# Copy order and filler products in a routing stage, and the place of three loads, in a vision-transformer tower

### What is the reference?

```python
# patch stage and window stage
x = layernorm(einsum('bchpwq,dcpq->bhwd', xp, patch_w) + patch_b) + positions
identity = x
x = gelu(x @ ff1_w + ff1_b) @ ff2_w + ff2_b        # y, stored to DRAM
x = sparse_attn(x) + identity                      # reads y
...
# cosine attention, then routing stage
o = einsum('nhlm,nhmd->nhld', attn, v) * head_scale
x = o.transpose(2, 0, 1, 3).reshape(L, N, C) @ out_w.T + out_b    # o is gathered by image, then projected
...
e = gelu(ln(x) @ r_in_w.T + r_in_b)
g = mean(e[:, 1:, :], axis=1, keepdims=True)
f = concatenate([e, broadcast(g)], axis=-1)
h1 = gelu(f @ r_o1_w.T + r_o1_b)
h2 = gelu(h1 @ r_o2_w.T + r_o2_b)
logits = h2 @ r_o3_w.T + r_o3_b
```

### What does the change do?

In the patch stage the three loads of y into `part_xs` are issued by SyncE in the fifth pass of its loop, ahead of the wait for y of that group, and no longer after the last store. In the routing stage ScalarE copies the transposed rows (`znT`) ahead of the gather of the next group (`oT`), and the 8 never-read products of TensorE in the second turn that projects are gone; the 14 of the first stay.

```diff
@@ patch_phase, SyncE
                     if 2 < i + 1 < GROUPS:
                         load_patches(i + 1)
+                    if i == 5:
+                        sp.wait_ge(y_stored, 64)
+                        for j in range(XRING):
+                            sp.dma_start(w["part_xs"][:, j, :, :].bitcast(F32), y_dram[j]).then_inc(w["tok_x_loaded"][j], 16)
                     sp.wait_ge(y_ready, 2 * i)
                     for a in range(2):
                         sp.dma_start(y_dram[2 * (i - 1) + a], yT[:, :, span(a, PART)].bitcast(F32)).then_inc(y_stored, 16)
 
-                sp.wait_ge(y_stored, 64)
-                for j in range(XRING):
-                    sp.dma_start(w["part_xs"][:, j, :, :].bitcast(F32), y_dram[j]).then_inc(w["tok_x_loaded"][j], 16)
                 sp.wait_ge(x1_stored, 16 * GROUPS)
@@ router_phase, TensorE
-                        if g < 2:
-                            stay_warm(pe, w, ps_l, 14 - 6 * g)
+                        if g == 0:
+                            stay_warm(pe, w, ps_l, 14)
@@ router_phase, ScalarE
                 for i in range(TURNS):
+                    g = at(i, L_TURN)
+                    if g is not None:
+                        wait(act, e_mm, g - 1)
+                        wait(act, zn_stored[g % 2], 32 * (g // 2))
+                        for c in range(2):
+                            act.wait_ge(turned, 2 * g + c + 1)
+                            split_high(act, znT[:, g % 2, :, :], ps_t, c).then_inc(zn_high, 1)
                     g = at(i, 0)
                     if g is not None:
                         wait(act, projected, TILES * (g - 1))
...
                                            columns[:, 8 * g:8 * (g + 1), :], ACT.Copy).then_inc(o_ready, 1)
-                    g = at(i, L_TURN)
-                    if g is not None:
-                        wait(act, e_mm, g - 1)
-                        wait(act, zn_stored[g % 2], 32 * (g // 2))
-                        for c in range(2):
-                            act.wait_ge(turned, 2 * g + c + 1)
-                            split_high(act, znT[:, g % 2, :, :], ps_t, c).then_inc(zn_high, 1)
```

### What does the profiler show before the change?

How to read it: one execution, slowest core, us unless ns; L and a number is a source line. 1 busy time by engine, 2 the same in 40 slices (tenths; PEclk the granted TensorE clock), 3 DMA queues, 4 the chain that set the end, 5 groups by cost and what they waited for, 6 DMA issues and landing times. The chain is left out here.

```text
span 1134.6 us, 28217 instructions
## 1 busy us (share of the span) xinstructions
PE 1080.3 (95%) x10569; PEld 910.2 (80%) x10569; DVE 746.7 (66%) x1589; ACT 591.3 (52%) x1070; POOL 498.1 (44%) x703
## 2 busy tenths in 40 slices
PE   8999999899998999998999988987999989999997
PEld 8988898578886888876777776665888878999987
DVE  4767676388885787755777765862888854445533
ACT  0333334278874555645777755753787843332331
POOL 3466646277775321116766641311777741111110
PEclk9999999999999999999999989999999999999999
DMA  8742231223231110100000004761233312222321
GB/s 281 182 150 98 97 139 42 84 71 114 86 99 44 43 55 28 55 29 1 3 3 2 3 3 126 237 226 30 86 101 102 86 44 65 78 58 57 80 63 43
DMA packets 101197, 90.57 MB, mean 80 GB/s; under 512 B 20439, under 2 KB 94746, under 8 KB 100060
## 3 DMA queue, kind: packets, MB, share of 16 engines
q1 hardware_dynamic: 101084, 89.03, 26.3%
HBM read 54.27 MB, written 34.74 MB: 78 GB/s over the span
## 5 line engine op out<-in xcount | busy, mean ns | idle before, releaser
L538 POOL TENSOR_TENSOR patch_hT_low<-patch_hT,patch_hT_high 128x512 fp32r<-128x512 f32 x48 | 65.6, 1387 | 12.8 <-DVE patch_hT_high L587 12.5
L224 PE MATMUL last_ps_f<-weights_fc,last_hT 128*128 128x192 f32 x384 | 67.0, 328 | 0.8 <-ACT last_hT L1995 0.8
L224 PE MATMUL patch_ps_patch<-front_patch_w,patch_raw 128*128 128x192 f32 x384 | 65.1, 326 | 2.0 <-DMA patch_raw<-in_patches 1.9
L224 PEld LDWEIGHTS patch_ps_patch<-front_patch_w,patch_raw 128*128 128x128 f32 x384 | 62.5, 190 | 2.9 <-issue 2.1
L224 PEld LDWEIGHTS last_ps_f<-weights_fc,last_hT 128*128 128x128 f32 x384 | 62.2, 190 | 2.6 <-ACT last_hT L1995 1.7
L1995 ACT ACTIVATE last_hT<-last_ps_h,weights_ffn_shift 128x512 f32<-128x512 f32 x48 | 33.1, 690 | 58.9 <-PE last_ps_h L277 58.9
L2023 POOL TENSOR_TENSOR last_rstd<-last_vare,last_power 128x4 f32<-128x4 f32 x8 | 8.1, 1015 | 121.9 <-DVE last_vare L2056 121.9
L511 ACT ACTIVATE patch_hT<-patch_ps_h,weights_ff_b 128x512 f32<-128x512 f32 x48 | 33.1, 690 | 54.3 <-PE patch_ps_h L277 48.3
L919 POOL TENSOR_TENSOR ffn_probs<-ffn_probs,ffn_rtotal 128x768 f32<-128x768 f32 x32 | 47.1, 1473 | 26.9 <-DVE ffn_rtotal L979 26.8
L919 POOL TENSOR_TENSOR tok_probs<-tok_probs,tok_rtotal 128x768 f32<-128x768 f32 x32 | 47.2, 1473 | 26.5 <-DVE tok_rtotal L979 26.5
L1444 ACT ACTIVATE mlp_hT<-mlp_ps_h,weights_ff_b 128x512 f32<-128x512 f32 x48 | 32.5, 678 | 44.7 <-PE mlp_ps_h L277 44.4
(11 more groups left out here) (327 smaller groups left out, 3377.7 us busy)
## 6 DMA issues: line engine op xcount, KB each, us to landing
patch_raw<-in_patches SPq DMA_DIRECT2D x8, 1536.0 KB, 8.0
scratch_y<-front_yT SPq DMA_DIRECT2D x16, 384.0 KB, 3.2
weights_part_xs<-scratch_y SPq DMA_DIRECT2D x16, 384.0 KB, 3.5
scratch_zn<-router_znT SPq DMA_DIRECT2D x16, 384.0 KB, 3.8
weights_part_xs<-scratch_zn SPq DMA_DIRECT2D x16, 384.0 KB, 3.5
ffn_res<-scratch_zb SPq DMA_DIRECT2D x16, 200.0 KB, 3.0
scratch_x<-patch_x SPq DMA_DIRECT2D x8, 384.0 KB, 4.3
tok_res<-scratch_x SPq DMA_DIRECT2D x16, 192.0 KB, 2.7
```

Source lines behind the costliest of these rows:

```text
L224: last = pe.matmul(out, a, b, start=(n == 0), stop=(n == len(lhs) - 1))
L538: pool.tensor_tensor(hT_low[:, k, :], hT[:, k % HRING, :], hT_high[:, k, :].bitcast(F32), ALU.subtract).then_inc(h_low, 1)
```

### How fast was the old version?

| what | value |
|---|---|
| median of 3 runs | 1146.31 us (1144.5 to 1147.77) |
| the profiled execution | 1136.36 us |
| its span in the profile | 1134.6 us, mean granted clock 0.991 |
| TensorE matmul busy | 1080.3 us, 95% |
| VectorE busy | 746.7 us, 66% |
| ScalarE busy | 591.3 us, 52% |
| GpSimd busy | 498.1 us, 44% |
| load of part_xs from y, issue to landing | 3.5 us |
| patch stage, window stage entered | 0 us, about 212 us |
| routing stage | about 686 to 780 us |

### What was predicted before the run?

The prediction took the kernel as bound by TensorE (95% busy). Its terms, 3.1 + 1.3 + 0.7 = 5.1 us, took 1146.3 to 1141.2 us, 8 times in 10 between 1138.3 and 1144.9.

### What happened to the run time?

Run time went down by 0.68%.

The changed kernel took 1135.9 us (median of 10 runs, 1132.39 to 1142.03), the kernel before 1144.9 us (median of 10 runs, 1139.09 to 1147.77); the three runs of before that were there ahead of the prediction had a median of 1146.31. The ratio is 0.9932, 95% interval 0.9907 to 0.9957: 7.8 us faster, 4.9 to 10.6.

A forecast was written before the change was run, and what follows sets the result against it.

The forecast's parts named there:

- The standing time: Hand-over from patch to window stage: early-issued loads take neither the 2.23 us nor the landing; TensorE starts 3.1 us earlier.
- The clock at the hand-over: Start of the window stage: TensorE's first products run at the upper clock level, counted as 1.3 us gained.
- The routing stage: Second-turn products gone and copy moved ahead: transposes about 1.8 us earlier, VectorE's 1.35 us wait gone; 0.7 us gained overall.
- the later gather: Routing stage: the gather, now behind the copy, ends near 702.0, so TensorE idles longer before its next projection.
- Turns in which TensorE has no idle time: Filled routing turns (8.00 of 8.00 us busy): the order of ScalarE's two copies moves only idle time.
- The feared way to the other side: Routing low clock earlier, some 8 us longer; hand-over gap still slows: about 6 us back, about 1148 us; slower: chance 0.05.

### Why the time came out below the forecast

**The cause of the gain.** It is the early issue of the three loads of y. With it alone the kernel took 0.990 (0.987 to 0.9929) of the time before, with the whole change 0.9932 (0.9907 to 0.9957), and with the routing stage's edits alone 0.9993 (0.9974 to 1.0012). The traces show two parts at the hand-over from the patch stage to the window stage. TensorE's gap there shrank from 4.99 to 1.97 us, 3.0 us, because SyncE no longer issues three loads (2.23 us) ahead of the stage's end and TensorE doesn't wait for their landing. And with the gap that short the granted clock mostly stayed at 1.00, in four of five such traces: filling the gap with 12 more never-read products (28 at the end of the patch stage for 16), the loads still late, shortened the way to the next feed-forward stage by 1.6 us. Together 4.6 us, and from the last product of y to the next feed-forward stage it took 165.68 us before and 161.08 after, which is just that.

**The standing time, forecast at 3.1 us: right.** The step was that TensorE would neither sit out the three issues nor wait for the landing. It measured 3.02 us, 2.1 of it from the earlier opening of the stage and 0.9 from the landing; the stage opened at 210.89, 1.3 us after the last issue.

**The clock at the hand-over, forecast at 1.3 us: right in kind, 1.6 us in the trace, but too certain and too narrow.** The 1.3 us stood in the sum as the author's estimate; no run shows that term, nor a length of gap below which the clock stays up. In the trace of before it was 0.52 in 667 to 671, behind a gap of 1.88 us that ended at 665.54, and 1.00 in 756 to 760, behind one of 2.15 us. What the runs showed at the hand-over is 1.6 us from the filled gap, with 1.00 in the 8 us from 212 on. With the early loads and the 16 never-read products at the end of the patch stage the clock stayed up in four of five traces, after gaps of 1.97 to 2.02 us. In the fifth it fell to 0.62 and 0.52 for 6.8 us after a gap of 1.98 us, and cost 3.1 us.

**The routing stage, forecast at 0.7 us gained: wrong, none was gained.** VectorE's step on the transposed rows waits for ScalarE's copy of them, and the forecast moved it and everything behind it up by up to 1.35 us. It no longer waited. But ScalarE's gather of the next group now stands behind the copy, and the third turn's projection on TensorE waits 2.92 us for it and the fourth's 1.70, where the waits for VectorE had been 2.52 and 0.90 us. To the first product of the second hidden layer it took 33.65 us, for 32.71 before; seven traces with the old routing stage and the 8 products kept lie between 31.88 and 33.51, three with the new order between 33.65 and 34.20. The prediction had named the later gather and still counted a gain. Turns in which TensorE has no idle time, forecast unchanged, grew by 0.06 us each (8.69 for 8.63 from transposes to transposes). In the runs all this is too small to be seen: with the two routing edits alone the kernel took 0.9993 (0.9974 to 1.0012) of the time before. The feared way to the other side, a low stretch that starts earlier and lasts 8 us longer without the 8 products, came only in its first half: it began 15.2 us into the stage for 18.3 before, and lasted 6.8 us in both. (Another 3.4 us of low clock near the stage's end is no trait of the new order, as two of the three traces of the kernel before have 6.8 us there.)

**The sum, 5.1 us, and the range: the term that failed is the clock.** It stood in the sum as 1.3 us, one fixed term at one place, and the clock in the rest of the execution stood in it at nothing. The one trace ahead of the forecast was no typical execution: it took 1136.4 us and had 20.5 us of low clock, while two further executions of the same kernel took 1145.1 and 1142.2 us and had 34.1 and 30.7 us. What they had beyond the first trace lay mostly early in the cosine attention stage (524 to 534) and at the end of the routing stage (760 to 770). Over the runs of one kernel the time rises by about 0.8 us for each 0.001 that the mean clock falls (a fit within the kernels, over 118 runs; 0.6 to 1.3 by kernel). The kernel before had a mean clock of 0.986, the whole change 0.9887: by that fit 2.2 us, of which the 3.4 us at the hand-over make up 1.2 (3.4 times 0.5 over 1135 us is 0.0015). The ten runs of the changed kernel spread from 0.979 to 0.995, so this difference by itself is not clear of noise. With the gap filled and the loads late it is: 0.9905 over 12 runs for 0.9860 over 24, a difference of 0.0045 (0.0024 to 0.0066). That is some 10 us less low clock in an execution, where the hand-over had 3.4 us, and by the fit 3.6 of the 4.9 us that the filled gap gained. A range whose lower end was 1138.3 had no room for this. The base was off too, and that was luck: 1146.31 us from three runs, 1144.9 from ten, which is 1.4 of the 5.3 us between the forecast and the measured 1135.9 us.

The three traces of the unchanged kernel (20.5, 30.7 and 34.1 us of low clock) differ in its amount, and no run here shows what sets it. In its cost two readings agree, 3.1 us for 6.8 us at the hand-over and 1.6 for the 3.4 us there, while the kernel with the early loads and no products in the gap lost only 2.2 us to its 6.8 us, of which 1.9 lay in the gap itself (from 208.29 on, with TensorE's first product at 210.19).

**What stays open.** The traces account for 4.6 us at the hand-over, less about 1 us of longer early turns in the routing stage; the runs say 7.8, and no less than 4.9. Filling the gap alone was worth 4.9 us in the runs (2.4 to 7.4) and 1.6 at the hand-over in its trace, and the mean clock of its runs says that most of the rest is fewer low stretches elsewhere. Why a shorter gap at one place leaves fewer of them in other stages is not shown, and whether the whole change has this effect as well is not clear of noise. Clock and standing time together (2.2 and 3.0 us, less 1) make 4.2 us, just under the interval's lower end of 4.9, and leave some 3.6 of the 7.8 us without an account. That the excess sat at the hand-over itself was tried and is refuted: three executions of the kernel before took 165.7 to 165.8 us from the last product of y to the next feed-forward stage. The two edits of the routing stage are not separated by the runs either.

### What carries over to other kernels?

Loads that the next stage needs first belong far ahead of the stage's end: here their issue (2.23 us) held up the opening of the next stage by 2.1 us and their landing its first product by 0.9 us. A gap on TensorE can cost twice, once as standing time and once in the products behind it, as the gap of 4.99 us did here (a granted clock of 0.65 behind it) and five of six gaps of about 2 us at the same place did not (1.00); with the wait left in place, filling it with unread products gave 4.9 us (2.4 to 7.4). Before a forecast of half a per cent, look at how much low clock the one trace has and how far its execution is from the median: if it is 8 us off, the range must be wide enough for that.

### What did the runs show of the hardware?

- The low clock (a granted clock of 0.50) came in several short stretches of an execution, each of 3.4 or 6.8 us in the three traces of the kernel before, and one program on one core had between 20.5 and 34.1 us of it in three executions, partly in different stages.
- After a gap of about 5 us (4.99 to 5.17) on TensorE at the hand-over the clock was low in all four traces that had it behind the 16 never-read products, each time for 3.4 us, and around one of 5.64 us without them it was low for 6.8 us. After a gap of about 2 us there (1.97 to 2.14) it was low in one trace of six.
- From the last DMA issue of the patch stage to the first instruction of the other engines in the next went 1.1 us in the trace before and 1.3 us in the one after, and there 0.2 us more to TensorE's first product.
- Twelve more never-read products in a gap at one place raised the mean clock of the whole execution from 0.9860 to 0.9905, by more than the 3.4 us of low clock at that place can account for.
